# Cross-attention and quantised feed-forward block: attention outputs split on ScalarE and VectorE, GpSimd's work rearranged

### Which function is being tuned?

```python
def _layernorm(x, eps=1e-05):
    return (x - mean(x)) / jnp.sqrt(var(x) + eps)

def xattn(x, context, mask, Wq, Wkv, Wproj, bproj):        # d = 32
    q = (x @ Wq) -> heads;  k, v = (context @ Wkv) -> heads
    attn = einsum('bhnd,bhmd->bhnm', q, k) * d ** -0.5
    attn = where(mask, -max, attn)
    attn = softmax of [attn, 0] over m, without its last column
    out = einsum('bhnm,bhmd->bhnd', attn, v) -> (B, N, C)
    return out @ Wproj + bproj

def ffn(x, ln_g, ln_b, w1, w2):
    h = (x - mu) * rsqrt(var + 1e-05) * ln_g + ln_b
    h = gelu(quant_int8(h) @ ternary(w1).T)      # quant_int8 scales by the 0.995 quantile of |h|
    return quant_int8(h) @ ternary(w2).T         # ternary(w): round(w / mean|w|) clipped to -1..1

x = x + xattn(_layernorm(x), ctx, mask, ...)
x = x + ffn(_layernorm(x), ...)
```

### What does the change do?

The high halves of the attention outputs are cast on ScalarE (`outputs_high`), the low ones are made on VectorE (`outputs_low`); before, VectorE cast the high ones and GpSimd made the low ones. The normalisation of a later group (`normalise`) moves from GpSimd, two operations a tile, to ScalarE, one a tile. The two inverse square roots of the second normalisation become one: with v the variance, the product of 1/sqrt(v+e) and 1/sqrt(v/(v+e)+e) is 1/sqrt(v(1+e)+e*e), and 14 linked operations of VectorE go away in every group (PER, the links of a turn, from 49 to 35). `h_tile` is cut in `h_values` and `h_eights`; for the last tile of a group the eights come behind the two sums `x1_sum`. GpSimd's list gets another order: the mask cast waits for the row maxima, the bias follows the low halves of the transposes, and the ternary weights wait for the second of the sums, their last subtraction standing in the next turn.

```diff
# GpSimd
-            def normalise(g):
-                pool.wait_ge(S["pe_q"], CC * g)
...
-            def outputs_low(g):
-                for c in range(CC):
-                    pool.wait_ge(S["dve_aoh"], CC * g + c + 1)
-                    nc.gpsimd.tensor_tensor(aoT_l[:, c, :], rden, aoT_h[:, c, :], ALU.subtract)\
-                        .then_inc(S["pool_ao"], 1)
-            def mask_and_bias(g):
-                pool.wait_ge(S["pe_a"], 8 * g)
+            def mask_cast(g):
+                pool.wait_ge(S["dve_mt"], g)
                 nc.gpsimd.tensor_copy(mask_bv[:, :, 0:KEYS], mask_uv[:, bass.ds(GT * g, GT), :])\
                     .then_inc(S["pool_mask"], 1)
-                bias(g)
-            def ternary(g):
+            def ternary(g, last=False):
                 pool.wait_ge(S["ld_piece"], 32 * (g + 1))
+                if not last:
+                    pool.wait_ge(S["dve_x1"], GT * g + 2)
...
+            def ternary_end(g):
                 pool.wait_ge(S["pool_mid"], 4 * (g + 1))
...
             def turn(g, first=False, last=False):
-                mask_and_bias(g + 1)
+                mask_cast(g + 1)
+                if not first:
+                    ternary_end(g - 1)
                 transpose_low(g + 1)
-                outputs_low(g)
+                bias(g + 1)
...
-                if not last:
-                    normalise(g + 2)
                 ternary(g)
# ScalarE
+            def normalise(g):
+                for t in range(GT):
+                    src = xs[:, bass.ds(GT * g + t, 1), :].rearrange("p a c -> p (a c)")
+                    nc.scalar.activation(xn[:, t, :], src, ACT.Identity, scale=ln_r[:, bass.ds(GT * g + t, 1)],
+                                         bias=ln_nmr[:, bass.ds(GT * g + t, 1)]).then_inc(S["xn"], 1)
             def reciprocal(g, c, first=False):
                 if c or not first:
-                    act.wait_ge(S["pool_ao"], CC * g + c)
+                    act.wait_ge(S["dve_aol"], CC * g + c)
...
+            def outputs_high(g, c):
+                act.wait_ge(S["dve_ao"], CC * g + c + 1)
+                nc.scalar.copy(aoT_h[:, c, :], rden).then_inc(S["act_aoh"], 1)
-            def evacuate_q(g, between=None):
+            def evacuate_q(g):
                 for c in range(CC):
-                    if c == 2 and between:
-                        between()
+                    if c >= 2:
+                        outputs_high(g - 1, c)
+                    if c == 2:
+                        reciprocal(g - 1, CC - 1)
                     act.wait_ge(S["pe_q"], CC * g + c + 1)
...
                 for c in range(2, CC):
                     act.wait_ge(S["pe_av"], CC * g + c - 1)
                     exp_chunk(g, c)
+                    outputs_high(g, c - 2)
...
                 if not last:
-                    evacuate_q(g + 1, lambda: reciprocal(g, CC - 1))
+                    evacuate_q(g + 1)
+                    if first:
+                        act.wait_ge(S["dve_lnrest"], 2)
+                    if not late:
+                        normalise(g + 2)
                 else:
                     guess_start()
                     guess_count()
+                    outputs_high(g, 2)
                     reciprocal(g, CC - 1)
+                    outputs_high(g, CC - 1)
...
             abs_sums()
+            act.wait_ge(S["dve_lnrest"], 1)
+            normalise(1)
# VectorE
                 tt(rden, bank[5], rden, ALU.mult).then_inc(S["dve_ao"], 1)
-                dve.wait_ge(S["dve_ao"], CC * g + c + 1)
-                copy(aoT_h[:, c, :], rden).then_inc(S["dve_aoh"], 1)
+            def outputs_low(g, c):
+                dve.wait_ge(S["act_aoh"], CC * g + c + 1)
+                tt(aoT_l[:, c, :], rden, aoT_h[:, c, :], ALU.subtract).then_inc(S["dve_aol"], 1)
...
-                ch.link(ts(v_2nd[:, :], mvbv[:, :, 1], LN_EPS, None, ALU.add))
+                ch.link(ts(v_2nd[:, :], mvbv[:, :, 1], 1.0 + LN_EPS, LN_EPS * LN_EPS, ALU.mult, ALU.add))
                 rsqrt(ch, rboth, v_2nd, nt1, GT)
-                ch.link(tt(nt1[:, 0:GT], rboth[:, :], rboth[:, :], ALU.mult))
-                ch.link(tt(v_2nd[:, :], nt1[:, 0:GT], mvbv[:, :, 1], ALU.mult))
-                ch.link(ts(v_2nd[:, :], v_2nd[:, :], LN_EPS, None, ALU.add))
-                rsqrt(ch, r2nd, v_2nd, nt1, GT)
-                ch.link(tt(rboth[:, :], rboth[:, :], r2nd[:, :], ALU.mult))
-            def h_tile(ch, g, t):
+            def h_values(ch, g, t):
...
+            def h_eights(ch, g, t):
...
                     if c == CC - 1 and not last:
-                        q_low(g + 1, (2, 3))
+                        q_low(g + 1, (2,))
                     if c == 0 and not first:
                         dve.wait_ge(S["spill"], 16 * g)
-                    if not first and not (last and c):
-                        h_tile(ch, g - 1, c)
+                    if not first and not (last and c) and c < CC - 1:
+                        h_values(ch, g - 1, c)
+                        outputs_low(g, c)
+                        settle()
+                        h_eights(ch, g - 1, c)
+                    else:
+                        outputs_low(g, c)
+                    if c == CC - 1 and not last:
+                        q_low(g + 1, (3,))
...
                 if not first:
-                    h_group_end(g - 1)
+                    h_values(ch, g - 1, GT - 1)
                 x1_sum(g, 0)
                 x1_sum(g, 1)
+                if not first:
+                    settle()
+                    h_eights(ch, g - 1, GT - 1)
+                    h_group_end(g - 1)
# TensorE
-                pe.wait_ge(S["pool_ao"], CC * (g + 1))
+                pe.wait_ge(S["dve_aol"], CC * (g + 1))
                 project(g, 0)
```

More of the change, by code:

```diff
@@ L251, in build @@
         nt1 = sb("nt1", TILES)
-        r2nd = sb("r2nd", GT)
         rboth = sb("rboth", GT)
@@ L301, in build @@
         act_mask dve_ql dve_ones kst_in act_qst dve_qst qst_in0 qst_in mst_in pe_den act_ln act_rden dve_den pe_av act_wq dve_wq
-        act_xh xn_low act_wp dve_wp dve_ao dve_aoh pool_ao pe_p dve_x1 dve_h smp_cnt smp_tot smp_step sel1_cnt sel1_acnt sel1_thr sel1_tot
+        act_xh xn_low act_wp dve_wp dve_ao act_aoh dve_aol pe_p dve_x1 dve_h smp_cnt smp_tot smp_step sel1_cnt sel1_acnt sel1_thr sel1_tot
         sel2_cnt sel2_acnt sel2_tot sel2_thr full1_cnt full1_tot full1_step full1_tile full2_cnt
@@ L561, in _ @@
             pool.wait_ge(S["pool_zero"], 5 + HPC)
-            pool.wait_ge(S["dve_lnrest"], 1)
-            normalise(1)
             pool.wait_ge(S["ld_bc"], 64)
@@ L567, in turn @@
             def turn(g, first=False, last=False):
-                mask_and_bias(g + 1)
+                mask_cast(g + 1)
+                if not first:
+                    ternary_end(g - 1)
                 transpose_low(g + 1)
-                outputs_low(g)
+                bias(g + 1)
                 if first:
                     pool.wait_ge(S["dve_half"], 1)
-                    pool.wait_ge(S["dve_lnrest"], 2)
                     pool.wait_ge(S["kst_in"], 16 * HPC * 3)
-                if not last:
-                    normalise(g + 2)
                 ternary(g)
@@ L582, in _ @@
             turn(GROUPS - 2, last=True)
-            outputs_low(GROUPS - 1)
-            ternary(GROUPS - 1)
+            pool.wait_ge(S["dve_mt"], GROUPS)
+            ternary_end(GROUPS - 2)
+            ternary(GROUPS - 1, last=True)
+            ternary_end(GROUPS - 1)
             for half in range(2):
@@ L723, in guess_count, with group @@
                     .then_inc(S["smp_cnt"], 1)
-            def group(g, first=False, last=False):
+            def group(g, first=False, late=False, last=False):
                 exp_chunk(g, 0)
@@ L779, in _ @@
             group(0, first=True)
-            with act.Fori(1, GROUPS - 1) as g:
+            with act.Fori(1, GROUPS - 2) as g:
                 group(g)
+            group(GROUPS - 2, late=True)
             group(GROUPS - 1, last=True)
@@ L1076, in h_tile @@
                 ch.link(stt(v, v, rboth[:, t:t + 1], b_bc[:, :], ALU.mult, ALU.add))
+            def h_eights(ch, g, t):
+                v = xs[:, bass.ds(GT * g + t, 1), :].rearrange("p a c -> p (a c)")
                 ch.link(ts(habs.bitcast(i32), v.bitcast(i32), 0x7FFFFFFF, None, ALU.bitwise_and))
@@ L1081, in h_tile @@
                 ch.link(last)
+            def h_tile(ch, g, t):
+                h_values(ch, g, t)
+                h_eights(ch, g, t)
             def h_group_end(g):
                 copy(cand1[:, bass.ds(GT * 32 * g, GT * 32)], eights[:, 0:GT * 32]).then_inc(S["dve_h"], 1)
-            PER = 49
+            PER = 35
             def turn(g, ch, first=False, last=False):
@@ L1122, in turn @@
                     if c == CC - 1 and not last:
-                        q_low(g + 1, (2, 3))
+                        q_low(g + 1, (2,))
                     if c == 0 and not first:
```

(12 more changed lines are left out.)

### What does the profiler show before the change?

The page is one execution under the profiler, slowest core; times in us unless marked ns, Lnnn a source line. Parts: engine busy times, 40 slices in busy tenths (PEclk is TensorE's granted clock), DMA queues, the critical chain, the costliest instruction groups (busy, mean ns, idle before and its releaser), DMA issues.

```text
span 958.6 us, 15174 instructions
## 1 busy us (share of the span) xinstructions
PE 804.0 (84%) x4784; PEld 381.3 (40%) x4784; DVE 791.8 (83%) x1918; ACT 555.7 (58%) x729; POOL 322.7 (34%) x240
## 2 busy tenths in 40 slices
PE   6799979999999999999999971199999101999998
PEld 4453443443533534534435221044444000555554
DVE  7777688889887897898887668769999888788885
ACT  3957407445355275254543564167876666888884
POOL 0173483583872954936826161000000000000000
PEclk9899999999999999999999985589999655999999
DMA  9992210312113013103121115047671002569992
GB/s 293 346 370 59 50 46 16 101 45 76 39 45 101 17 43 116 45 26 89 45 90 25 46 66 221 21 176 299 275 285 61 0 1 101 196 229 358 363 365 101
DMA packets 54584, 125.75 MB, mean 131 GB/s; under 512 B 11870, under 2 KB 25054, under 8 KB 49298
## 3 DMA queue, kind: packets, MB, share of 16 engines
q1 hardware_dynamic: 49840, 110.20, 32.7%
q10 hardware_dynamic: 4705, 15.07, 4.1%
HBM read 69.58 MB, written 46.14 MB: 121 GB/s over the span
## 4 chain that ended last, share of the span: by engine, by line
PE 51%; DVE 36%; issue 7%; ACT 4%; SPq 1%; DMA 1%; DVEq 1%; ACTq 0%; POOL 0%; POOLq 0%
PE quad L1814 12%; DVE mid L1313 10%; PE quad L1587 6%; PE quad L1482 6%; DVE m_max L1028 5%; DVE piece L1341 4%; PE quad L1804 3%; PE quad L1561 3%; PE quad L1556 3%; PE quad L1565 3%; PE quad L1553 3%; PE quad L1513 2%; PE quad L1541 2%; PE quad L1518 2%; PE quad L1532 1%
## 5 line engine op out<-in xcount | busy, mean ns | idle before, releaser
L653 ACT ACTIVATE wmix<-quad 128x512 f32<-128x512 f32 x160 | 81.8, 609 | 148.7 <-PE quad L1541 148.7
L1814 PE MATMUL quad<-wmix,piece 128*128 128x512 bf16 x512 | 116.4, 381 | 0.0
L1754 PE MATMUL quad<-wmix,stage 128*128 128x512 bf16 x512 | 114.4, 385 | 1.3 <-ACT stage L809 1.3
L537 POOL TENSOR_TENSOR stage<-late,stage 128x512 f16<-128x512 f32 x32 | 45.8, 1432 | 157.4 <-DVE stage L1051 157.4
L1028 DVE TENSOR_REDUCE m_max<-quad 128x8 f32<-128x1240 f32 x64 | 90.2, 1448 | 6.3 <-PE quad L1518 6.2
L1482 PE MATMUL quad<-wmix,stage 128*128 128x512 f16 x384 | 91.1, 393 | 0.9 <-DVE m_max L1028 0.4
L1754 PEld LDWEIGHTS quad<-wmix,stage 128*128 (+1 forms) x512 | 50.5, 99 | 61.9 <-issue 4.8
L1587 PE MATMUL quad<-stage,wmix 128*128 128x512 f16 x336 | 75.0, 379 | 0.0
L1814 PEld LDWEIGHTS quad<-wmix,piece 128*128 128x128 bf16 x512 | 49.1, 98 | 53.7 <-issue 1.1
L883 ACT COPY piece<-quad 128x2048 bf16<-128x2048 bf16 x32 | 59.6, 1863 | 17.1 <-PE quad L1804 17.1
L1513 PE MATMUL quad<-mask_b,mats 128*128 128x310 bf16 x256 | 47.3, 308 | 17.8 <-DVE m_max L1028 7.4
(11 more groups left out here) (277 smaller groups left out, 1779.4 us busy)
## 6 DMA issues: line engine op xcount, KB each, us to landing
stage<-z_spill SPq DMA_DIRECT2D x24, 1024.0 KB, 7.6
z_spill<-qst SPq DMA_DIRECT2D x24, 512.0 KB, 2.8
z_spill<-piece SPq DMA_DIRECT2D x18, 512.0 KB, 2.6
xs<-in_w ACTq DMA_DIRECT2D x8, 1024.0 KB, 9.1
piece<-in_w SPq DMA_DIRECT2D x16, 512.0 KB, 4.4
x_spill<-xs SPq DMA_DIRECT2D x8, 1024.0 KB, 3.9
qst<-x_spill SPq DMA_DIRECT2D x32, 256.0 KB, 7.7
out<-qst SPq DMA_DIRECT2D x32, 256.0 KB, 7.4
```

The lines of the kernel that those rows point to most:

```text
L653: nc.scalar.activation(PT[:, c % 2, i, :], bank[i], ACT.Exp, scale=SCALE)\
L1754: last = mm(dst[:, n * GW:(n + 1) * GW], hqT[:, k, bass.ds(P * t, P)], w1T[:, k, j:j + per_bank, :], start=k == 0, stop=k == CC - 1)
L1814: last = mm(bank[4 + k % 4], q2T[:, k % 2, j, :], w2T[:, j // JP, j % JP, :], start=j == 0, stop=j == JT - 1)
```

### How long did it take before?

| | before |
|---|---|
| time, median of 3 | 959.07 us (954.6 to 960.0) |
| profiled execution | 960.62 us, span 958.6 us |
| TensorE matmul busy | 804.0 us (84%) |
| VectorE busy | 791.8 us (83%) |
| ScalarE busy | 555.7 us (58%) |
| GpSimd busy | 322.7 us (34%) |
| one turn of a middle group, 189 to 254 us | 65.0 us: TensorE 61.96, VectorE 55.66, ScalarE 31.59, GpSimd 40.71 busy; granted clock 1.00 |

### What was expected?

TensorE, almost without a gap from the row maxima's end to the queries' end, was taken to bound that stretch; some 6 us over the turns plus 1 at the start, tail even, made 959 + 7 = 966 us, between 949 and 977.

### Did it help?

The edit cost 1.1% of the run time.

| | before | changed |
|---|---|---|
| time, median of 5 | 959.07 us (954.6 to 962.9) | 968.90 us (967.5 to 970.4) |
| ratio to before | | 1.0109, 95% interval 1.007 to 1.0148 |
| profiled execution, span | 960.62 us, 958.6 us | 967.48 us, 965.7 us |
| VectorE busy | 791.8 us | 744.2 us |
| ScalarE busy | 555.7 us | 592.2 us |

A forecast was written before the change was run, and what follows sets the result against it.

The forecast's parts named there:

- The shorter list of VectorE is worth only the 0.99 us that TensorE waits for it: Attention turn, before the reciprocal for `head_out`: VectorE comes about 4 us earlier, but a turn gains only TensorE's 0.99 us wait.
- The cast on ScalarE, behind four copies, takes that gain back before the projection: End of a turn: last high half cast after copies ending at 244.2, so the projection starts near 245.6, as before at 245.72.
- The eights behind the sums put the maxima off by 0.9 us a turn: After the projection: sum 0.65, wait 0.3, eights 1.6; row maxima start 2.6 us after it instead of 1.67, 0.9 lost.
- Six or seven turns, some 6 us: Attention turns together: the 0.9 us lost in each, over six or seven turns, costs some 6 us.
- One us for the normalisation on ScalarE before the first turn: Start of the kernel, before the first turn: the normalisation on ScalarE adds 1 us.
- The tail evens out: 3 us saved, 3 us lost to ScalarE's guesses: Tail: the 14 operations save about 3 us; ScalarE's guesses, now behind the last cast, cost about as much.
- The rival: Turn's end: low half ready early, eights fill VectorE's waiting; 0.99 us kept, up to 1 more, about 946 us; faster 0.27.

### Why was the prediction right?

Forecast were 966 us, between 949 and 977, slower as the likeliest case; measured were 968.9 us against 959.1. The main cause of the slowdown is the place of the eights: with the largest magnitudes of a group's last tile put back in front of the two residual sums, and nothing else undone, the changed kernel took 952.3 us, 16.6 less, and was faster than the kernel before. The second cause is the last high half's cast on ScalarE: with that alone back on VectorE it took 958.0 us, 10.9 less. With both undone it took 946.4 us, 22.5 less, so the two differences overlap by 5 us. That overlap is not in the turns: in the profiled executions the six turns behind the first (each counted from one copy of the row maxima to the next) became 13.2, 4.8 and, with both, 17.9 us shorter. By these traces it is in the start, which differed by up to 3 us from one to another, and in the tail behind the last group's maxima.

Point by point:

- *The shorter list of VectorE is worth only the 0.99 us that TensorE waits for it.* Right in kind and nearly in size. The kernel before with the single inverse square root alone had turns of 63.88 instead of 65.09 us, so 1.2 us, though the 14 operations that went had taken 5.5 us. What bounds this stretch of the turn is TensorE's list, without a wait for VectorE's divisions once they come in time; that VectorE had 36% of the chain of waits said little about what a shorter VectorE would bring.
- *The cast on ScalarE, behind four copies, takes that gain back before the projection.* Right: ScalarE cast the last high half at 243.65 us, VectorE had the low half at 244.99, and the projection began at 245.05 after waiting 0.86. Counted from the start of the turn it began at 44.31 us against 44.58 before; with the cast on VectorE at 43.37.
- *The eights behind the sums put the maxima off by 0.9 us a turn.* Right in kind, and in part by luck in size. The maxima started 2.85 us after the end of the projection instead of 1.67, which is 1.18 and not 0.9 (forecast were 2.6, and the last tile's eights themselves at 1.6; they took 1.70); the projection kept 0.28 us where the forecast let it keep 0.1. So a turn at full clock took 66.01 instead of 65.09 us, 0.92 more. The reason is order alone: the first of the maxima needs VectorE, and VectorE did the eights when it could have started the maxima, after standing idle for 1.86 us until the projection had ended. In front of the sums the eights filled the time of that waiting and the maxima started after 1.11 us.
- *Six or seven turns, some 6 us.* Too small by what the forecast did not see: a lower clock. The later maxima leave TensorE idle for 2.14 us, and behind that its granted clock fell in every second turn (a mean of 0.82 in the 4 us around one such pause and 0.75 in the next 4), which makes these turns 67.0 us. Six turns lost 7.81 us in the profiled executions instead of 5.5: three turns at the lower clock cost 3.1 more, and the kernel before had one such turn itself, 0.9 us. With the eights in front TensorE's idle time was 0.40 us, and the clock stayed full in all turns.
- *One us for the normalisation on ScalarE before the first turn.* Not borne out. The start took 61.92 us in the changed kernel and 60.57 before, but 60.26 with the eights moved back and the same normalisation, so the difference does not come from it. Over the six kernels' traces it was 60.3 to 63.3 us, one execution each; what sets it was not looked for.
- *The tail evens out: 3 us saved, 3 us lost to ScalarE's guesses.* Right in both terms: from the start of the last group's statistics to its values took 5.11 instead of 7.88 us, and the projection of the last group began 40.67 instead of 38.10 us behind the last copy of the maxima, as most of ScalarE's guesses at the quantile now stand behind its last cast. Missed was that a set of the eights meets GpSimd there and takes 4.12 us instead of 0.43 for its first operation; the whole tail came out 0.75 us longer.
- *Missed on the other side:* the first turn became 2.8 us shorter. Before, GpSimd's last subtraction of the ternary weights held a small operation of VectorE for 3.96 us there, and TensorE waited 3.63 us for it; the subtraction now waits until the maxima are out. The two kernels with GpSimd's old order had a first turn of 74.6 us, the four with the new one 70.8 to 71.8. By the traces the whole loss was 7.1 us, and the forecast's sum was 7, which is in part luck: the six turns lost 1.8 us more than the 6 forecast, the start and the tail together 1.1 more, and this first turn, which was not foreseen, gave 2.8 back. By the medians the loss was 9.8 us.
- *The rival*, that each turn keeps its gain if the low half is ready in time and the eights fill time in which VectorE waits anyway, was priced at 946 us. Neither condition held in the changed kernel. Where both were made to hold, the time was 946.4 us. The mechanism is borne out, with turns of 63.35 us against 65.09; that the number fits so closely is in part chance, since a first turn 3.8 us shorter than before and a start 2.7 us longer, both in that trace, were not in its price.

Of the 48 us of work that VectorE lost and the 90 that GpSimd lost, little comes back in the time: the first turn's 2.8 us, 1.2 us in a turn whose projection is not held up, and the 2.8 us of the last statistics. The kernel before with the one inverse square root alone (946.2 us, its profiled execution 953.1) is as fast by the median as the changed kernel with both costs undone (946.4 us). In their traces the latter has the shorter turns, 63.35 against 63.88 us. What GpSimd's new order and the normalisation on ScalarE do, each by itself, was not measured.

### What carries over to other kernels?

Price a shorter list by the wait that it ends, not by the work that it loses: 5.5 us of operations were worth 1.2 us, because the engine behind them waited about 1 us for them and no longer. Before an operation is moved behind another, look where its engine stands idle: the same eights cost nothing in front of a sum that waits for the projection, and over a microsecond behind it. And a pause of TensorE can cost more than its length when its clock falls behind it (here 1 us more in every second turn), so look at the granted clock of the stretch that follows.

### What did the hardware show?

TensorE had been busy nearly without a gap through the projection and two blocks of scores behind it, then stood idle about 2.1 us, and its granted clock fell behind some of these pauses and not behind others of the same length: in every second turn of the changed kernel, and in three of five turns where only the cast was moved back. Four matmuls that take 0.70 us at 2.4 GHz then took 1.22 us, in 4 us with a mean granted clock of 0.70, which is nearer to the lower of the two levels, 1.2 GHz. With the eights in front of the sums the pauses were 0.4 us, and behind them it did not fall. The Trainium skill, "TensorE: Matmul & The Clock Gate", section "What's actually happening", says that the clock follows how busy TensorE has been of late; the trace agrees, with the 0.75 behind the pause. What picks the turn was not tried.

An operation of GpSimd held one of VectorE nearly to its own end in two places. The first pair is from the first turn of the kernel before, with the matmuls that waited for it, the second pair from the tail of the changed kernel:

```profile
130.42 4.11 POOL L549 TENSOR_TENSOR piece<-piece 128x2048 bf16<-128x2048 f32 x1
...
130.65 3.96 DVE L1034 TENSOR_TENSOR m_col<-m_neg,m_col 128x64 f16<-128x64 f32 x1
...
134.66 0.40 PE L1624 MATMUL quad<-mats,m_col 128*32 128x128 f16 x4 [3.63 <-DVE m_col L1034]
```

```profile
581.06 4.07 POOL L534 TENSOR_TENSOR piece<-piece 128x2048 bf16<-128x2048 f32 x1
...
581.30 4.12 DVE L1089 TENSOR_SCALAR late<-xs 128x512 int32<-128x512 int32 x1
```

Both operations of VectorE end 0.1 and 0.3 us behind GpSimd's; elsewhere they take 0.22 and 0.43 us. The Trainium skill, "SBUF — State Buffer", section "Who interferes with whom", says that the two engines share a pair of ports that one instruction holds to its end, against operations of VectorE with two inputs in SBUF or in a two-port mode; the trace agrees, with 3.96 and 4.12 us. It does not agree for every operation of GpSimd: beside the first two of its operations with a scalar on the ternary weights (6.11 us together, from 562.21 us in the kernel before, and 5.67 elsewhere) VectorE's operations with two inputs took 0.75 us and the one that takes the magnitudes 0.43 to 0.47, as alone.
